# The first group of an attention-and-FFN kernel with four tiles of x ahead of the weights' low parts

**Trace summary.** How to read it: one execution, slowest core, us unless ns; L and a number is a source line. 1 busy time by engine, 2 the same in 40 slices (tenths; PEclk the granted TensorE clock), 3 DMA queues, 4 the chain that set the end, 5 groups by cost and what they waited for, 6 DMA issues and landing times.

```text
span 1024.4 us, 16580 instructions
## 1 busy us (share of the span) xinstructions
PE 922.7 (90%) x4272; PEld 751.0 (73%) x4272; DVE 793.2 (77%) x1287; ACT 589.6 (58%) x1161; POOL 724.6 (71%) x580
## 2 busy tenths in 40 slices
PE   2875999999999999989998999989998999899864
PEld 1664887877887877877886877877887788777643
DVE  6879777786869686877878686887778696889863
ACT  2477554466545653565555654556446564568984
POOL 5315778587776868587777867587758778588885
PEclk9986999999999999999999999999999999999996
DMA  7014664266525564356515563456525652566301
GB/s 238 13 36 115 161 164 114 58 154 164 140 60 138 150 148 107 74 146 167 142 45 147 155 154 78 99 150 167 127 55 146 156 146 67 128 201 174 90 32 61
DMA packets 153577, 124.61 MB, mean 122 GB/s; under 512 B 33616, under 2 KB 132176, under 8 KB 153552
## 3 DMA queue, kind: packets, MB, share of 16 engines
q1 hardware_dynamic: 153552, 124.33, 47.1%
HBM read 45.48 MB, written 3.28 MB: 48 GB/s over the span
## 4 chain that ended last, share of the span: by engine, by line
POOL 48%; issue 31%; PE 8%; DVE 7%; ACT 2%; SPq 1%; POOLq 1%; DMA 1%; DVEq 0%; ACTq 0%
POOL pT L961 25%; POOL rope_a L956 8%; POOL wqkv_lo L945 5%; POOL oT_lo L966 5%; PE ps_s L611 3%; POOL wo_lo L949 2%; SPq L494 1%; PE ps_r L663 1%; POOL rstd L938 1%; PE ps_s L634 1%; DVE x_sb L1044 1%; PE ps_s L635 1%; PE ps_s L636 1%; DVE prob L1118 1%; PE ps_s L693 1%
## 5 line engine op out<-in xcount | busy, mean ns | idle before, releaser
L961 POOL TENSOR_TENSOR pT<-pT,pT_hi 128x512 fp32r<-128x512 f32 x288 | 373.7, 1318 | 140.7 <-ACT pT_hi L798 140.5
L788 ACT ACTIVATE prob<-ps_s,neg_max 128x128 f32<-128x128 f32 (+7 forms) x256 | 188.3, 738 | 132.3 <-DVE neg_max L1113 94.0
L798 ACT CAST pT_hi<-pT 128x512 fp32r<-128x512 f32 x288 | 172.3, 619 | 122.4 <-PE ps_o L650 77.2
L1118 DVE STREAM_TRANSPOSE prob<-prob 128x768 f32<-128x768 f32 (+4 forms) x192 | 185.3, 968 | 69.8 <-ACT prob L788 69.2
L1113 DVE CUSTOM_DVE_ANT_0 ps_s<-ps_s,mask_b 128x128 f32<-128x128 f32 (+7 forms) x256 | 188.9, 768 | 20.1 <-PE ps_s L636 19.3
L634 PE MATMUL ps_s<-kT_hi,qT_hi 128*128 128x512 f32 (+3 forms) x384 | 136.8, 356 | 18.2 <-ACT prob L788 7.9
L648 PE MATMUL ps_o<-pT_hi,v_hi 128*128 128x512 f32 x288 | 118.7, 412 | 31.3 <-DVE o_sb L1134 23.5
L956 POOL TENSOR_TENSOR rope_a<-rope_a,rope_b 128x1024 f32<-128x1024 f32 (+1 forms) x48 | 106.1, 2210 | 41.4 <-DVE rope_b L1091 41.4
L635 PE MATMUL ps_s<-kT_lo,qT_hi 128*128 128x512 f32 (+3 forms) x384 | 133.2, 347 | 0.0
L636 PE MATMUL ps_s<-kT_hi,qT_lo 128*128 128x512 f32 (+3 forms) x384 | 133.0, 346 | 0.0
L611 PE MATMUL ps_s<-xT_hi,wqkv_hi 128*128 128x512 f32 x384 | 121.8, 398 | 3.1 <-ACT prob L788 3.1
(11 more groups left out here) (103 smaller groups left out, 1619.3 us busy)
## 6 DMA issues: line engine op xcount, KB each, us to landing
pT<-prob SPq DMA_DIRECT2D x192, 128.0 KB, 2.6
pT<-prob SPq DMA_DIRECT2D x192, 96.0 KB, 2.4
inv_b<-inverses SPq DMA_DIRECT2D x64, 256.0 KB, 3.5
pT<-prob SPq DMA_DIRECT2D x128, 112.0 KB, 2.6
pT<-prob SPq DMA_DIRECT2D x128, 80.0 KB, 2.2
stage<-in_L_attn_wq_dram SPq DMA_DIRECT2D x32, 256.0 KB, 2.6
stage<-in_L_attn_wo_dram SPq DMA_DIRECT2D x64, 128.0 KB, 2.9
pT<-prob SPq DMA_DIRECT2D x64, 64.0 KB, 2.1
```

Of the source, the lines that this page charges most:

```text
L788: nc.scalar.activation(to[:, i], src, ACT.Exp, bias=neg_max[:, c:c + 1], scale=-1.0, accum_out=row_sum[:, c:c + 1]).then_inc(exp_done, 1)
L798: nc.scalar.copy(by_quad(pT_hi[:, b % HI_BUFS, :]), pT_block(b).bitcast(F32)).then_inc(pT_hi_done, 1)
L961: nc.gpsimd.tensor_tensor(block, block.bitcast(F32), by_quad(pT_hi[:, b % HI_BUFS, :]).bitcast(F32), ALU.subtract).then_inc(pT_lo_done, 1)
L1118: nc.vector.transpose(prob_unit(u), prob_unit(u)).then_inc(prob_turned, 1)
```

**Old kernel.**

| what | value |
|---|---|
| median of three runs | 1021.77 us (1020.4 to 1025.68) |
| the profiled execution's own time | 1026.15 us |
| its span in the trace | 1024.4 us |
| TensorE matmul busy | 922.7 us (90%) |
| VectorE busy | 793.2 us (77%) |
| GpSimd busy | 724.6 us (71%) |
| ScalarE busy | 589.6 us (58%) |
| span's chain that ended last | GpSimd 48%, issue 31%, TensorE 8%, VectorE 7% |

**Task.**

```python
x = x + _layernorm(attn(_layernorm(x), wq, wk, wv, wo))
x = x + _layernorm(ffn(_layernorm(x), weight, bias))
# attn: q, k, v = x @ wq, x @ wk, x @ wv; rope on q and k; causal softmax(q k^T / sqrt(128)) @ v; @ wo
# ffn:  w_q = per-group grid of weight; x_q = per-token grid of x; x_q @ w_q^T + bias
```

**Modification.** On TensorE, the first projection stands behind four transpositions of x, not six. On ScalarE, the fourth tile's high part stands ahead of the third weight slice. On VectorE, the first four tiles are normalised and split in one run, and the scales of the feed-forward weight (Z0) move behind the rotation of the first projection. On GpSimd, the inverse roots of four tiles stand ahead of the first weight slice's low part. The loop and the last part are as they were.

```diff
     ("TensorE", "first"): """
-        N0' N1' N2' N3' N4' N5' P0' P1' N6' P2' N7' U0' P3' S0' S1' S2' S3' S4' P4' S5' S6' S7' P5' O0' O1'
+        N0' N1' N2' N3' P0' N4' N5' P1' N6' P2' N7' U0' P3' S0' S1' S2' S3' S4' P4' S5' S6' S7' P5' O0' O1'
     ("ScalarE", "first"): """
-        K0' K1' N0' N1' N2' K2' N3' K3' N4' N5' L0' y0' C0' N6' N7' L1' U0' V0' C1' C2' y1' S0' S1' S2' S3'
+        K0' K1' N0' N1' N2' N3' K2' K3' N4' N5' L0' y0' C0' N6' N7' L1' U0' V0' C1' C2' y1' S0' S1' S2' S3'
     ("VectorE", "first"): """
-        A0' A1' B0' B1' A2' A3' I0' B2' N0' N1' N2' A4' B3' A5' A6' N3' B4' B5' Z0' B6' A7' N4' N5' P0' B7'
+        A0' A1' B0' B1' A2' A3' I0' B2' B3' N0' N1' N2' N3' A4' A5' A6' B4' B5' A7' B6' N4' N5' P0' Z0' B7'
         Y0' P1' N6' C0' N7' P2' C1' C2' V0' P3' S0' S1' S2' D0' Y1' S3' D1' S4' R0' D2' D3' R1' P4' S5' Y2'
     ("GpSimd", "first"): """
-        A0' A1' K0' A2' K1' A3' A4' K2' A5' K3' A6' A7' P0' P1' L0' P2' P3' P4' E0' L1' E1' L2' P5' E2' L3'
+        A0' A1' A2' A3' K0' K1' A4' K2' A5' K3' A6' A7' P0' P1' L0' P2' P3' P4' E0' L1' E1' L2' P5' E2' L3'
```

**After the run.** Change in run time: +0.44%.

The changed kernel takes 1026.32 us (median; 1024.33 to 1030.59) against 1021.95 us (1019.2 to 1025.68) for the kernel before. The ratio is 1.0044 with a 95% interval of 1.0033 to 1.0055, so by the ratio the change costs 4.5 us (3.4 to 5.6).

What follows compares the result with a forecast made beforehand. The chain through the first projection, its rotation and VectorE's order to the second rotation was taken to bound; that rotation coming 4 to 6 us later, counted as 4.2 us lost, gave 1026.0 us, range 1020.5 to 1031.0.

Steps and rivals of the forecast that it cites:

- The end of the first projection, 25.5 to 28 us: TensorE, first stage: last weight slice comes at about 23 to 25 us, so the projection ends at 25.5 to 28, before 32.10.
- The first rotation at 29 to 31 us: VectorE: moved transpositions and copies, some 3.5 us, follow the projection; its rotation starts at 29 to 31 instead of 32.13.
- Four pieces in series behind it: Ahead of the second rotation: rotation, Z0, y0 and Y0's end take 15.8 us, against 8.74; it starts at 45 to 47.
- The second projection's wait for the PSUM slot: TensorE: the second projection, in the first's PSUM slot, waits for the first rotation but ends ahead of Y0.
- The loop does not win the delay back: After the second rotation: no visible slack for its 4 to 6 us delay; 4.2 us taken, a little being absorbed.
- The way to not slower that I had named: Engine overlap and later low-clock TensorE waits absorb the delay; the projection's 4.6 us gain carries through: 1017.2 us, no separate chance.

**Why the prediction was right.**

The prediction was 1026.0 us, a little slower, and the kernel takes 1026.32 us, 4.5 us more than before. The main cause is the place of Z0, the scales of the feed-forward weight, on VectorE. With Z0 alone moved back ahead of the first rotation the changed kernel took 1021.64 us; with Z0 alone moved behind that rotation the kernel before took 1031.16 us. Unchanged, the kernel before took 1021.95 us, and 1022.67 when run again beside these two. One step was right in its number and wrong in its reason, the first below.

- *The end of the first projection, 25.5 to 28 us.* I had the projection wait for the low part of the last of four weight slices (24.24 us before, which I put at 23 to 25 after) and, before, for two more transpositions of x. The fourth tile's low part came at 17.92 us (I had put it at 17 to 19), the last slice's at 24.27 and the projection's end at about 26.2 (the last matmul pair starts at 25.53 and takes 0.62). But in neither kernel did the weights hold the projection back. Before, TensorE waited for the sixth tile's normalisation ahead of the transposition at 24.59 us, and came to the last slice only at 30.57. After, the projection started at 18.02 us, behind the fourth tile's low part, ran its 24 matmuls without a gap for 8.1 us, and came to the last slice at 24.62, 0.35 us after that was ready. With TensorE's order alone changed it ran from 20.98 to 28.82 us, also without a gap and with the last slice ready at 23.82. So the end fell into my range by luck. In the changed kernel the matmuls took some 0.43 us each at first and 0.23 at the end; the profile gives a granted clock of 1.00 for 18 to 23 us, so why the first ones were slow stays open.
- *The first rotation at 29 to 31 us.* It started at 29.34, 2.79 us earlier than before, of the 5.95 us by which the projection ended earlier (26.15 against 32.10). One term was mis-sized and one was missing: the two moved transpositions with their copies took 2.5 us (25.99 to 28.54), not 3.5, and then VectorE waited 0.81 us for the sine table, which landed after 10.3 us. The two errors nearly cancel.
- *Four pieces in series behind it.* I summed the rotation 3.7, Z0 3.6, y0 (ScalarE's rounding of the feed-forward weight, which needs Z0) 7.1 and the end of Y0 (the last steps of that weight on VectorE) 1.4 to 15.8 us, against 8.74 before. The trace shows 15.95 us (29.34 to 45.29), and 15.95 us again where Z0 alone was moved in the kernel before (32.49 to 48.44). Before, Z0 had run from 24.45 to 28.0 us, in time that VectorE otherwise spends waiting for the first projection (with Z0 moved away that wait was 5.56 us, against 1.70 before), and y0 ran on ScalarE beside the rotation. What the change gave up was this overlap.
- *The second projection's wait for the PSUM slot hides behind that.* It waited 6.06 us, ran at a granted clock of 0.50 to 0.54 from 33 to 37 us and still ended near 40.5 us, before VectorE asked for it at 45.29. With TensorE's order alone changed the kernel took 1022.47 us (ratio 0.9988, 0.9971 to 1.0006): this wait costs nothing that can be measured there. I had not seen that it makes the second rotation 1.78 us late in that run, and that the fourth comes 0.94 us early all the same (56.83 against 57.77).
- *The loop does not win the delay back.* The second rotation is 4.42 us late, the fourth one 3.54 (61.31 against 57.77), the clearing of y_acc 3.86 (105.69 against 101.83), and the time 4.5 (3.4 to 5.6). I had taken 4.2 of an estimated 4 to 6.
- *The way to not slower that I had named*, that the projection's gain carries through and later waits take up the delay, did not come: the gain at the first rotation was 2.79 us, and the series behind it grew by 7.2 (15.95 against 8.74).

TensorE's order explains none of the loss, but it is next in line: with Z0 put back, VectorE waits 3.61 us for the second projection, and the 1.91 us by which the first rotation then still is early (30.22 against 32.13) end there.

The series also shows why a busy share tells little here. VectorE was busy for 2.00 of the 5 us from 40 to 45 us after, against 4.91 before, while over the whole span its share hardly moved (789.1 us against 793.2).

**What to carry to other kernels.**

Work that an engine does while it would only wait costs little or nothing; ask of each piece that a reordering moves which wait it filled, and what another engine starts only when it is done. Here 3.6 us on VectorE carried 7.1 us on ScalarE behind it, and VectorE's own next step waited for both; put back into the wait, the same 3.6 us made the first rotation only 0.88 us later (30.22 against 29.34). A gain at the head of a chain is worth something only if everything up to the next joint comes earlier: 2.79 us were won at the first rotation and 7.2 lost before the second.

**What the runs showed of the hardware that I had not expected.**

A stage that starts later can end earlier when TensorE keeps its clock. With Z0 put back, the second rotation is 1.76 us later than before (42.63 against 40.87), but the fourth is 0.96 us earlier (56.81 against 57.77). The fourth rotation before, and with Z0 put back:

```profile
57.77 1.22 DVE L1087 TENSOR_TENSOR rope_a<-ps_s,cos_t 128x1024 f32<-128x1024 f32 x1 [3.47 <-PE ps_s L611]
```

```profile
56.81 1.23 DVE L1087 TENSOR_TENSOR rope_a<-ps_s,cos_t 128x1024 f32<-128x1024 f32 x1 [0.66 <-PE ps_s L611]
```

The stretches of 5 us from 45 to 55 us show it (start and end, length, then busy time and instructions of TensorE's matmuls, its weight loads, VectorE, ScalarE and GpSimd, granted clock, DMA share, GB/s). Before:

```profile
45.00:50.00 5.00, 1.54 (x9) 1.30 (x7) 4.97 (x6) 1.75 (x4) 4.19 (x2) 0.80 0.00 0
50.00:55.00 5.00, 5.00 (x13) 3.84 (x13) 3.47 (x4) 4.38 (x9) 1.28 (x1) 0.52 0.00 0
```

The changed kernel with Z0 put back:

```profile
45.00:50.00 5.00, 3.96 (x20) 3.08 (x18) 4.96 (x5) 1.01 (x3) 3.60 (x2) 1.00 0.00 0
50.00:55.00 5.00, 4.36 (x21) 3.69 (x22) 4.56 (x6) 3.23 (x7) 2.31 (x2) 1.00 0.00 0
```

Before, TensorE was busy for 1.54 of 5 us and then, from 50 to 55 us, ran most of the fourth projection at a granted clock of 0.52, close to the 1.2 GHz level. With Z0 put back, the second and third projections ran later and lay close to the fourth; TensorE was busy for 3.96 us and the clock stayed at 1.00, the 2.4 GHz level. From the transposition of the values ahead of the fourth projection to that projection's rotation it is 8.98 us before (48.79 to 57.77) and 6.17 us there (50.64 to 56.81). With TensorE's order alone changed in the kernel before, the clock stayed at 1.00 there as well (3.98 us busy from 45 to 50). So a second rotation that is late by 1.8 us cost nothing in the two kernels with an early Z0. That the clock is the reason is read from the traces; no run was made for it alone.

The two levels show in the matmuls themselves. In the kernel before, six matmuls of 128x512 take 2.56 us at the lower level (51.41 to 53.97), 0.427 us each, and 1.37 us at the higher one (55.75 to 57.12), 0.228 us each. The Trainium skill, page "TensorE: Matmul & The Clock Gate", section "Wait — 56ns, not 53.3ns?", states 426.7 and 215.7 ns between starts for this width; this case's trace agrees at the lower level and shows 12 ns more at the higher.

The normalisation of one tile on VectorE took 0.46 to 0.55 us in some places and 1.5 to 2.7 in others; beside one of GpSimd's weight parts it was 2.06 to 2.08 twice in either kernel: in the changed kernel the one at 12.68 us overlaps GpSimd's weight parts, and the one at 22.48 ends at 24.56, just after the weight part of 22.41 has ended (24.27). The Trainium skill, page "SBUF — State Buffer", section "SBUF: two separate sides", says that these two engines share a port pair, which an instruction that uses it holds as an exclusive lock until it has ended; the trace agrees, with 0.53 us alone and 2.08 beside a weight part of 1.86.
